# Projecting the next layer's keys, values and queries inside the feed-forward turns

## The chip, the cores and the metric

The kernel runs as one program on the 8 cores of one Trainium2 chip. Each core computes its own 512 rows of the result; what it needs of the others it computes itself, so the cores don't talk to each other. The metric is the device time in microseconds of the slowest core, the median of several runs.

## The reference

Two blocks with adaptive layer norms. Almost all that matters here is the first block's mixer, four layers over all 4096 tokens of 256 channels (kept by every core, since each layer sums over all tokens):

```python
for i in range(4):
    residual = x
    q, k, v = x @ Wq[i] + bq[i], x @ Wk[i] + bk[i], x @ Wv[i] + bv[i]
    Q, K = elu(q) + 1, elu(k) + 1
    KV, Ksum = sum over tokens of K * v, sum over tokens of K
    V = Q * KV / (Q * Ksum + 1e-6)
    a = gelu(gelu(V @ Wo[i] + bo[i]))
    x = layernorm(a + residual) * ln1_s[i] + ln1_b[i]
    residual = x
    f = gelu(gelu(x @ W1[i] + b1[i]) @ W2[i] + b2[i])     # 256 -> 1024 -> 256
    x = layernorm(f + residual) * ln2_s[i] + ln2_b[i]
```

After it come a mixture of eight experts, a gated linear attention and a routed feed-forward. In the fourth layer and behind it a core works only on a window of 832 tokens (its 512 and 320 ahead of them), but the fourth layer's sums still run over all 4096.

## The kernel before, in words

Activations lie with channels on the partitions (two chunks of 128) and tokens along the free axis. Each product of float32 is made of three matmuls in a reduced form: high weights by high data, low weights by high data, high weights by low data. So every activation is split: a copy to the reduced form (the high part), and a subtraction on GpSimd (POOL) for the low part. Weights are split in the same way, on ScalarE (high, `whi`) and GpSimd (low, `wlo`), from staging buffers that DMAs fill.

`setup` normalises the input and loads the first weights. `layers` then runs the four layers. Its tokens are cut in 8 tiles of 512 (`FULL_TILES`); the last layer's window is cut in 320 and 512. Every engine has its own list of instructions, written in a fixed order, and waits on semaphores that others raise. In each layer:

- The projection stage is a list of units, `units(L)`: seven tiles' keys and values ("kv"), two tiles' queries ("q"), the eighth tile's kv, then the other six q. A kv unit is 24 matmuls of 512 columns, a q unit 12, each with its own split of the input (`high` on VectorE, `xa_l` on GpSimd). ScalarE takes four `Relu`s and one `Exp` per unit (L616, L617, L619), VectorE the rest of elu and the sums over tokens (`project`, L945 to L965). The last kv gives `tot` (L963), the sums on which all that follows depends.
- `prologue(L)` takes tile 0 through the attention: `value` (VectorE: denominator L976, reciprocal L978, product L980, a chunk of 128 channels at a time), the product with `Wo` (`product_a`), two gelus (`gelus_a`), the residual sum (`sum_a`), transposes to token rows (`tokens_a`), statistics, the deviation on GpSimd (L219), normalisation (L212), transposes back (`channels_a`), and the scaling on ScalarE (`evac_norm_a`, L649 and L650). Six q units stand between these steps. In the last layer, which has two q units only, none stands there.
- `turn(L, j)`, one for each tile: the feed-forward of tile j (eight first products of six matmuls, `hidden(n)` on ScalarE twice for value and high part, `h_l` on GpSimd, eight second products), and between these the attention of tile j+1 (`product_a`, `tokens_a`, `channels_a`), the `value` of tile j+2 on VectorE and the second norm of tile j−1 (`tokens_b`, `channels_b`).

The next layer's projection stage begins when the last turn's products have ended, and the second norm of the last tile is closed within its first units. The eight banks of PSUM are divided by hand: 0 and 1 for first products, 2 and 3 for second products, 4 and 5 for the attention, 6 and 7 for the second norm; the projection stage uses 0 to 5.

The order in one turn of TensorE before:

```python
at_product, at_tokens, at_channels = (3, 5, 7) if j == 0 else (0, 4, 6)
for n in range(FC + 2):
    if n < FC:
        first_product(n)
    if n >= 2:
        second_product(n - 2)
    ...
```

## Time and profile before

| what | us |
|---|---|
| median of 3 runs | 1666.45 (1666.13 to 1666.9) |
| span of the profiled execution, slowest core | 1670.0 (cores: 1658.5 to 1670.0) |
| TensorE (PE) matmuls busy | 1391.2, 83% |
| VectorE (DVE) busy | 1032.4, 62% |
| ScalarE (ACT) busy | 913.7, 55% |
| GpSimd (POOL) busy | 782.6, 47% |

A profile is one execution, taken on the slowest of the cores. Times in it count from the span's start. Ends of matmuls are modelled and overlap the next, so the distance from one start to the next is what a matmul costs. "Clock" is the TensorE clock that was granted in a stretch, as a share of full speed.

### The profile page before, as it was taken

How to read it: one execution, taken by the hardware profiler on the slowest of the kernel's cores; microseconds unless marked ns; L12 is line 12 of the kernel's file. 1: busy time of each engine (PE TensorE's matmuls, PEld its weight loads, DVE VectorE, ACT ScalarE, POOL GpSimd, SP SyncE). 2: the span in 40 equal slices, each digit the busy share in tenths (PEclk: the TensorE clock that was granted, in tenths of full speed). 3: DMA queues.
4: the chain of work that ended last, by engine and by line, in shares of the span. 5: the costliest groups of instructions: out<-in, count | busy, mean ns of one | idle time of the engine just before them, and what ended most of it. 6: DMA issues, size and time to landing. Idle time of an engine off the chain costs nothing. (4 is left out here: it accounts for less than half of the span.)

```text
span 1670.0 us, 20938 instructions; the slowest of 8 cores (1658.5 to 1670.0 us)
## 1 busy us (share of the span) xinstructions
PE 1391.2 (83%) x6246; PEld 1113.3 (67%) x6246; DVE 1032.4 (62%) x1701; ACT 913.7 (55%) x1381; POOL 782.6 (47%) x515
## 2 busy tenths in 40 slices
PE   6886999998987999988868999988565899965496
PEld 6664777776756777776646777776464787754274
DVE  6598676743797666644896666627843566745311
ACT  2567556665576565655676556655444676633211
POOL 2564554545653545555644454455323675325111
PEclk9997999999877899999979999999887899977598
DMA  6110000000200000000100000000210435030000
GB/s 197 51 57 1 1 1 1 1 1 2 60 16 1 0 1 1 1 1 13 56 9 1 1 1 1 1 1 26 76 49 1 133 102 152 26 111 19 0 1 13
DMA packets 16084, 49.50 MB, mean 30 GB/s; under 512 B 1236, under 2 KB 6748, under 8 KB 12904
## 3 DMA queue, kind: packets, MB, share of 16 engines
q1 hardware_dynamic: 15976, 48.17, 9.6%
q8 instruction: 54, 0.88, 0.2%
q14 instruction: 54, 0.44, 0.1%
HBM read 47.61 MB, written 0.55 MB: 29 GB/s over the span
## 5 line engine op out<-in xcount | busy, mean ns | idle before, releaser
L560 POOL TENSOR_TENSOR h_l<-hf,h_h 128x512 fp32r<-128x512 f32 (+1 forms) x208 | 275.1, 1328 | 236.8 <-ACT h_h L695 236.5
L692 ACT ACTIVATE hf<-ps,prm 128x512 f32<-128x512 f32 (+1 forms) x208 | 142.5, 685 | 311.9 <-PE ps L124 226.0
L119 PE MATMUL ps<-xa_h,whi 128*128 128x512 f32 x360 | 155.4, 432 | 38.1 <-DVE neg L956 21.7
L119 PE MATMUL ps<-x_h,whi 128*128 128x512 f32 (+1 forms) x416 | 174.2, 419 | 15.5 <-ACT x L650 8.5
L517 POOL TENSOR_TENSOR xa_l<-xcur,xa_h 128x1024 fp32r<-128x1024 f32 (+1 forms) x58 | 145.1, 2507 | 74.5 <-DVE xa_h L899 71.2
L120 PE MATMUL ps<-x_h,wlo 128*128 128x512 f32 (+1 forms) x416 | 166.5, 400 | 0.0
L857 PE MATMUL ps<-h_h,whi 128*128 128x512 f32 (+1 forms) x416 | 165.1, 397 | 0.0
L858 PE MATMUL ps<-h_h,wlo 128*128 128x512 f32 (+1 forms) x416 | 163.9, 394 | 0.0
L120 PE MATMUL ps<-xa_h,wlo 128*128 128x512 f32 x360 | 152.0, 422 | 0.0
L978 DVE RECIPROCAL V<-V 128x512 f32<-128x512 f32 (+1 forms) x44 | 145.1, 3299 | 5.2 <-DVE V L976 0.9
L695 ACT ACTIVATE h_h<-ps,prm 128x512 fp32r<-128x512 f32 (+1 forms) x208 | 141.7, 681 | 0.0
L616 ACT ACTIVATE pos<-ps,prm 128x512 f32<-128x512 f32 (+1 forms) x116 | 79.5, 685 | 103.2 <-PE ps L124 93.1
L124 PE MATMUL ps<-x_l,whi 128*128 128x512 f32 (+1 forms) x416 | 133.9, 404 | 1.9 <-DVE x_l L997 1.0
L861 PE MATMUL ps<-h_l,whi 128*128 128x512 f32 (+1 forms) x416 | 131.2, 397 | 5.1 <-POOL h_l L560 5.0
L124 PE MATMUL ps<-xa_l,whi 128*128 128x512 f32 x360 | 122.5, 424 | 11.8 <-POOL xa_l L517 11.8
L119 PEld LDWEIGHTS ps<-xa_h,whi 128*128 128x128 f32 x360 | 75.5, 210 | 62.5 <-issue 46.3
L119 PEld LDWEIGHTS ps<-x_h,whi 128*128 128x128 f32 x416 | 81.2, 195 | 38.7 <-issue 25.2
L528 POOL TENSOR_TENSOR v_l<-V,v_h 128x512 fp32r<-128x512 f32 (+1 forms) x44 | 63.5, 1445 | 85.7 <-ACT v_h L633 85.7
L124 PEld LDWEIGHTS ps<-x_l,whi 128*128 128x128 f32 x416 | 79.4, 196 | 26.2 <-issue 10.7
L861 PEld LDWEIGHTS ps<-h_l,whi 128*128 128x128 f32 x416 | 76.9, 191 | 28.4 <-issue 14.0
L124 PEld LDWEIGHTS ps<-xa_l,whi 128*128 128x128 f32 x360 | 72.2, 205 | 34.8 <-issue 19.9
L857 PEld LDWEIGHTS ps<-h_h,whi 128*128 128x128 f32 x416 | 80.6, 194 | 16.7
(321 smaller groups left out, 3259.2 us busy)
## 6 DMA issues: line engine op xcount, KB each, us to landing
xcur<-in_wmoe SPq DMA_DIRECT2D x10, 1024.0 KB, 6.0
wide<-in_wmoe SPq DMA_DIRECT2D x6, 1024.0 KB, 5.1
stage_b<-in_wl SPq DMA_DIRECT2D x16, 320.0 KB, 3.0
xt<-in_x SPq DMA_DIRECT2D x8, 512.0 KB, 7.8
stage_b<-in_wl SPq DMA_DIRECT2D x16, 256.0 KB, 2.7
xcur<-in_wf SPq DMA_DIRECT2D x4, 1024.0 KB, 10.7
wide<-in_wmod SPq DMA_DIRECT2D x2, 1536.0 KB, 13.7
stage_a<-in_wl SPq DMA_DIRECT2D x4, 768.0 KB, 5.8
```

What stands on the lines that cost most here:

```text
L119: pe.matmul(out, wh, mh, start=start and i == 0, stop=False)
L120: pe.matmul(out, wl, mh, start=False, stop=False)
L124: mm = pe.matmul(out, wh, ml, start=False, stop=stop and i == k - 1)
L517: pool.tensor_tensor(xa_l[:, i % 2, :, 0:w], xcur[:, :, a:a + w], xa_h[:, i % 2, :, 0:w].bitcast(F32), ALU.subtract).then_inc(s["xa_l_s"], 1)
L560: pool.tensor_tensor(h_l[:, n % R_HH, 0:w], hf[:, n % R_HF, 0:w], h_h[:, n % R_HH, 0:w].bitcast(F32), ALU.subtract).then_inc(s["h_l_s"], 1)
L616: act.activation(pos[:, i % 2, c, 0:w], ps[:, bank, 0:w], ACT.Relu, bias=vec(L, bias, c))
L692: act.activation(hf[:, n % R_HF, 0:w], ps[:, n % R_BANK, 0:w], ACT.Gelu_apprx_tanh, bias=vec(L, "b1", n))
L695: act.activation(h_h[:, n % R_HH, 0:w], ps[:, n % R_BANK, 0:w], ACT.Gelu_apprx_tanh, bias=vec(L, "b1", n)).then_inc(s["h_s"], 1)
L857: pe.matmul(ps[:, 2 + c, 0:w], wh, h_h[:, n % R_HH, 0:w], start=n == 0, stop=False)
L858: pe.matmul(ps[:, 2 + c, 0:w], wl, h_h[:, n % R_HH, 0:w], start=False, stop=False)
L861: mm = pe.matmul(ps[:, 2 + c, 0:w], weight(whi, W_2, n, D, c), h_l[:, n % R_HH, 0:w], start=False, stop=n == FC - 1)
L978: dve.reciprocal(out, out).then_inc(s["rec_s"], 1)
```

## The change

Tokens are cut in nine tiles, the same in all layers: 320, seven of 512, and 192 (`TILES`). The first layer's projection is a stage of its own (`first`), one tile after another with keys, values and queries. From the second layer on, turn j (j ≥ 2) of the layer before projects tile j−2: the split of the tile, keys, values and, for most tiles, queries. A short `border` stands between two layers: the last two tiles' keys and values, some queries, and the close of the last tile's second norm. `prologue` has no projection units left on TensorE. The queries of the last tile, and in two layers of tile 5, are finished in it by ScalarE and VectorE.

Within a turn the order is new too: the last two second products of a tile come in the next turn, between its first products; the attention product of tile j+2 comes at the end of turn j; `tokens_a` and `channels_a` come earlier, `tokens_b` and `channels_b` later. The last tile's second norm uses banks 4 and 5, since the projections use 6 and 7 (keys, then values, in the same banks) and 4 and 5 (queries). Weights are staged in pieces of 512 columns through four slots in place of two larger buffers, and their splits are spread over `border`, `prologue` and the turns. Positive and negative halves of elu have one buffer for keys and one for queries, where units took turns with two.

The core of the diff:

```diff
-FULL_TILES = tuple((t * T, T) for t in range(NT))
-WINDOW_TILES = ((0, HALO), (HALO, T))
+LAST_W = N - WIN - (N - WIN) // T * T
+TILES = ((0, HALO),) + tuple((HALO + t * T, T) for t in range((N - HALO) // T)) + ((N - LAST_W, LAST_W),)
+NL = len(TILES)
+WINDOW_TILES = TILES[:2]
...
+        IN_TURN = ((), (0, 1, 2, 3, 4), (0, 1, 2, 3, 4), (0, 1))
...
         @block.scalar
             def turn(L, j):
...
+                if j and j + 1 < n_t:
+                    gelus_a(L, j + 1)
                 for n in range(FC):
                     hidden(n)
+                    if n == 0 and j == 0:
+                        v_high(L, 1, 1)
+                    if n == 1:
+                        if j:
+                            gelu_f2(L, j - 1)
+                        else:
+                            gelus_a(L, 1)
+                    if n == (1 if j else 3) and j + 2 < n_t:
+                        v_high(L, j + 2, 0)
+                    if n == 2 and more and j >= 2:
+                        relus(L + 1, "k", j - 2)
+                        at_end = j == END and j - 2 in Q_ORDER[L + 1]
+                        if at_end:
+                            relus(L + 1, "q", j - 2)
+                        if j - 3 in IN_TURN[L + 1]:
+                            exps(L + 1, "q", j - 3)
+                        exps(L + 1, "k", j - 2)
+                        if at_end:
+                            exps(L + 1, "q", j - 2)
+                    if n == (2 if j else 5) and j + 1 < n_t:
+                        evac_a(L, j + 1)
+                    if n == (3 if j else 4) and j + 2 < n_t:
+                        v_high(L, j + 2, 1)
+                    if n == 5 and more and j - 2 in IN_TURN[L + 1]:
+                        relus(L + 1, "q", j - 2)
+                    if n == 7 and j:
+                        evac_b(L, j - 1)
...
         @block.tensor
+            def border(L):
+                more = L < LAYERS - 1
+                for n in (FC - 2, FC - 1):
+                    second_product(L - 1, END, n)
+                keys(L, END - 1)
+                tokens_b(L - 1, END)
+                if more:
+                    queries(L, END - 1)
+                values(L, END - 1)
+                channels_b(L - 1, END)
+                keys(L, END)
+                values(L, END)
+                if more:
+                    queries(L, END)
+                    queries(L, 5)
             def prologue(L):
...
                 product_a(L, 0)
                 tokens_a(L, 0)
                 channels_a(L, 0)
             def turn(L, j):
...
+                for n in range(FC):
+                    first_product(L, j, n)
                     if n >= 2:
+                        second_product(L, j, n - 2)
+                    elif j:
+                        second_product(L, j - 1, FC - 2 + n)
+                    if n == 1 and j == 0:
+                        product_a(L, 1)
+                    if n == (1 if j else 3) and j + 1 < n_t:
+                        tokens_a(L, j + 1)
+                    if more and j >= 2:
+                        if n == 2:
+                            keys(L + 1, j - 2)
+                            if j == END and j - 2 in Q_ORDER[L + 1]:
+                                queries(L + 1, j - 2)
+                        if n == 3:
+                            values(L + 1, j - 2)
+                        if n == 4 and j - 2 in IN_TURN[L + 1]:
+                            queries(L + 1, j - 2)
+                    if n == (2 if j else 5) and j + 1 < n_t:
+                        channels_a(L, j + 1)
+                    if n == 5 and j:
+                        tokens_b(L, j - 1)
+                    if n == 7:
+                        if j:
+                            channels_b(L, j - 1)
+                        if j + 2 < n_t:
+                            product_a(L, j + 2)
...
         @block.vector
+            def border(L):
+                more = L < LAYERS - 1
+                split_high(L, split_of(L, END - 1, "k"))
+                sum_b(L - 1, END)
+                measure_b(L - 1, END)
+                norm_b(L - 1, END)
+                key_value(L, END - 1)
+                split_high(L, split_of(L, END, "k"))
+                if more:
+                    query(L, END - 1)
+                key_value(L, END)
+                if more:
+                    split_high(L, split_of(L, 5, "q"))
             def prologue(L):
                 value(L, 0, 0)
+                if L < LAYERS - 1:
+                    query(L, END)
                 value(L, 0, 1)
+                if 0 < L < LAYERS - 1:
+                    query(L, 5)
                 value(L, 1, 0)
                 sum_a(L, 0)
+                measure_a(L, 0)
+                denominator(L, 1, 1)
                 norm_a(L, 0)
+                quotient(L, 1, 1)
                 rest_a(L, 0)
+                product(L, 1, 1)
             def turn(L, j):
+                n_t, more = len(tiles(L)), L < LAYERS - 1
+                if j + 2 < n_t:
+                    value(L, j + 2, 0)
+                if more and j >= 2:
+                    split_high(L + 1, split_of(L + 1, j - 2, "k"))
+                if j + 1 < n_t:
+                    sum_a(L, j + 1)
+                    measure_a(L, j + 1)
+                if j + 2 < n_t:
+                    denominator(L, j + 2, 1)
+                if j + 1 < n_t:
+                    norm_a(L, j + 1)
+                if j:
+                    sum_b(L, j - 1)
+                if j + 2 < n_t:
+                    quotient(L, j + 2, 1)
+                    product(L, j + 2, 1)
+                if more and j - 3 in IN_TURN[L + 1]:
+                    query(L + 1, j - 3)
+                if more and j >= 2:
+                    key_value(L + 1, j - 2)
+                    if j == END and j - 2 in Q_ORDER[L + 1]:
+                        query(L + 1, j - 2)
+                if j + 1 < n_t:
+                    rest_a(L, j + 1)
+                if j:
+                    measure_b(L, j - 1)
+                    norm_b(L, j - 1)
```

`tokens_b(L, t)` for t from 1 on also waits until `key_value` of the next layer's tile t−1 has read bank 6; `queries` of a tile in a turn wait for `evac_a`; the `denominator` of tile t waits until `product_a` of tile t−1 has ended (except for tile 1, which has a buffer of its own).

## Rows read from the trace of the kernel before

**Rows 1.** Busy time by stretch: us, engines (instructions), granted clock, DMA share, GB/s

```profile
core 4: us, PE busy (x) PEld busy (x) DVE busy (x) ACT busy (x) POOL busy (x), PEclk, DMA share, GB/s
...
158.00:402.00 244.00, 229.47 (x1069) 181.07 (x1068) 149.48 (x247) 142.53 (x223) 125.38 (x92) 0.99 0.00 1
402.00:516.00 114.00, 90.70 (x342) 71.11 (x341) 92.37 (x136) 76.98 (x108) 61.91 (x30) 0.81 0.11 28
```

**Rows 2.** Timeline of ScalarE, first hidden step of turns 0, 1, 2, 7; next layers

```profile
start us, us, engine line op out<-in xcount [idle before <-releaser]
...
162.07 0.69 ACT L692 ACTIVATE hf<-ps,prm 128x512 f32<-128x512 f32 x1
...
193.29 0.69 ACT L692 ACTIVATE hf<-ps,prm 128x512 f32<-128x512 f32 x1 [0.20 <-PE ps L124]
...
225.47 0.74 ACT L692 ACTIVATE hf<-ps,prm 128x512 f32<-128x512 f32 x1
...
377.55 0.74 ACT L692 ACTIVATE hf<-ps,prm 128x512 f32<-128x512 f32 x1
...
520.16 0.69 ACT L692 ACTIVATE hf<-ps,prm 128x512 f32<-128x512 f32 x1
...
885.13 0.69 ACT L692 ACTIVATE hf<-ps,prm 128x512 f32<-128x512 f32 x1
...
1225.65 0.53 ACT L692 ACTIVATE hf<-ps,prm 128x320 f32<-128x320 f32 x1 [2.45 <-PE ps L124]
```

**Rows 3.** Timeline of TensorE in turns: 512 columns, transposes, 320 columns

```profile
292.54 0.39 PE L857 MATMUL ps<-h_h,whi 128*128 128x512 f32 x1
292.77 0.39 PE L858 MATMUL ps<-h_h,wlo 128*128 128x512 f32 x1
...
300.05 1.04 PE L133 MATMUL ps<-ident,ga 128*128 128x128 f32 x8
...
1236.03 0.31 PE L119 MATMUL ps<-x_h,whi 128*128 128x320 f32 x1
1236.17 0.31 PE L120 MATMUL ps<-x_h,wlo 128*128 128x320 f32 x1
```

**Rows 4.** Groups by line: count, busy us, mean ns, idle before

```profile
L978 DVE RECIPROCAL V<-V 128x512 f32<-128x512 f32 (+1 forms) x44 | 145.1, 3299 | 5.2 <-DVE V L976 0.9
...
L517 POOL TENSOR_TENSOR xa_l<-xcur,xa_h 128x1024 fp32r<-128x1024 f32 (+1 forms) x58 | 145.1, 2507 | 74.5 <-DVE xa_h L899 71.2 <-ACT xa_h L666 3.2
...
L965 DVE SCALAR_TENSOR_TENSOR wide<-neg,pos 128x1024 f32<-128x1024 f32 (+1 forms) x26 | 55.7, 2140 | 2.8
...
L649 ACT ACTIVATE x_h<-ps,prm 128x512 fp32r<-128x512 f32 (+1 forms) x52 | 40.4, 778 | 24.6 <-PE ps L140 24.6
...
L899 DVE CAST xa_h<-xcur 128x1024 fp32r<-128x1024 f32 (+1 forms) x46 | 37.4, 820 | 51.7 <-PE ps L861 47.8 <-PEq L86 2.0 <-PE ps L124 1.9
...
L985 DVE TENSOR_TENSOR ga<-ga,xcur 128x1024 f32<-128x1024 f32 (+1 forms) x26 | 31.4, 1208 | 11.2 <-ACT ga L643 11.0 <-issue 0.3
```

**Rows 5.** Timeline, last layer: last keys' sums, `tot`, normalisation, first feed-forward matmul

```profile
1194.76 0.69 DVE L945 TENSOR_SCALAR neg<-neg 128x1024 f32<-128x1024 f32 x1 [1.43 <-ACT neg L619]
...
1199.46 0.19 DVE L963 TENSOR_REDUCE tot<-acc 128x4 f32<-128x32 f32 x1
...
1217.88 1.44 DVE L212 TENSOR_SCALAR ga<-ps,mv_a,rstd_a 128x256 f32<-128x256 f32 x3 [1.10 <-POOL rstd_a L219]
...
1223.55 0.61 PE L119 MATMUL ps<-x_h,whi 128*128 128x320 f32 x1 [2.60 <-ACT x L650]
```

**Rows 6.** Timeline of GpSimd and VectorE in the last layer's projection stage

```profile
1138.05 1.57 POOL L505 TENSOR_TENSOR wlo<-stage_b,whi 128x640 fp32r<-128x640 f32 x1 [3.43 <-ACT whi L624]
...
1138.18 1.98 DVE L949 SCALAR_TENSOR_TENSOR neg<-neg,pos 128x512 f32<-128x512 f32 x1
...
1140.10 0.68 DVE L949 SCALAR_TENSOR_TENSOR neg<-neg,pos 128x512 f32<-128x512 f32 x1
```

**Rows 7.** Timeline of ScalarE where it changes from gelu to exponential

```profile
1134.17 0.68 ACT L617 ACTIVATE neg<-ps,nprm 128x512 f32<-128x512 f32 x1
1134.92 1.28 ACT L619 ACT_TABLE_LOAD   x1
1136.21 1.06 ACT L619 ACTIVATE neg<-neg 128x1024 f32<-128x1024 f32 x1
```

More of the change, by code:

```diff
@@ L546, in prologue @@
                 v_low(L, 1, 0)
+                deviation_a(L, 0)
+                if L:
+                    low(L, 10)
+                    low(L, 11)
             def turn(L, j):
[L549 to L550 removed]
+                n_t, w, g = len(tiles(L)), width(j), g_of(L, j)
                 for n in range(FC):
[L552 to L558 removed]
@@ L576, in _ @@
+            for L in range(LAYERS):
+                border(L) if L else first()
+                prologue(L)
+                for j in range(len(tiles(L))):
+                    turn(L, j)
+            deviation_b(LAYERS - 1, len(WINDOW_TILES) - 1)
         @block.scalar
@@ L729, in _ @@
+            for L in range(LAYERS):
+                border(L) if L else first()
+                prologue(L)
+                for j in range(len(tiles(L))):
+                    turn(L, j)
+            gelu_f2(LAYERS - 1, len(WINDOW_TILES) - 1)
+            evac_b(LAYERS - 1, len(WINDOW_TILES) - 1)
         @block.tensor
         def _(pe):
-            def tokens_b(L, t):
-                g = L * NT + t
-                pe.wait_ge(s["y2_s"], g + 1)
-                wait(pe, s["evac_b"], g)
-                to_tokens(pe, ps, 6, f2, tiles(L)[t][1], ident).then_inc(s["tr_b"], 1)
@@ new lines, in first, with border @@
+            def first():
+                for t in range(NL):
+                    keys(0, t)
+                    values(0, t)
+                    queries(0, t)
+            def border(L):
+                more = L < LAYERS - 1
+                for n in (FC - 2, FC - 1):
+                    second_product(L - 1, END, n)
+                keys(L, END - 1)
+                tokens_b(L - 1, END)
+                if more:
+                    queries(L, END - 1)
[3 more added lines that the diff above has]
+                values(L, END)
+                if more:
+                    queries(L, END)
+                    queries(L, 5)
@@ L885, in _ @@
+            for L in range(LAYERS):
+                border(L) if L else first()
+                prologue(L)
+                for j in range(len(tiles(L))):
+                    turn(L, j)
+            last = len(WINDOW_TILES) - 1
+            for n in (FC - 2, FC - 1):
+                second_product(LAYERS - 1, last, n)
+            tokens_b(LAYERS - 1, last)
+            channels_b(LAYERS - 1, last)
         @block.vector
         def _(dve):
-            def high(L, i):
-                kind, t = units(L)[i]
-                a, w = (FULL_TILES if kind == "kv" else tiles(L))[t]
-                if i == 0:
-                    wait(dve, s["w2_mm"], FC * NT * L)
-                if i >= 2:
-                    dve.wait_ge(*products_of_unit(L, i - 2))
-                if kind == "kv" and L:
-                    dve.wait_ge(s["evac_b"], NT * (L - 1) + t + 1)
-                dve.tensor_copy(xa_h[:, i % 2, :, 0:w], xcur[:, :, a:a + w]).then_inc(s["xa_h_s"], 1)
@@ new lines, in measure_b, with norm_b, first @@
+            def measure_b(L, t):
+                g = g_of(L, t)
+                dve.wait_ge(s["tr_b"], g + 1)
+                statistics(dve, ps, 4 if t == END else 6, width(t), s["st_b"], s["ag_b"], s["var_b"], g + 1, m.stats_b, m.mv_b, m.veps_b, 1e-6)
+            def norm_b(L, t):
+                dve.wait_ge(s["rs_b"], g_of(L, t) + 1)
+                normalise(dve, ps, 4 if t == END else 6, width(t), yn_b, m.mv_b, m.rstd_b).then_inc(s["nm_b"], 1)
+            def first():
+                split_high(0, 0)
+                split_high(0, 1)
+                for t in range(NL):
+                    key_value(0, t)
+                    if t + 2 < NL:
+                        split_high(0, t + 2)
+                    if t < END:
+                        query(0, t)
@@ L1031, in turn @@
-                sum_b(L, norm)
-                if v is not None:
-                    value(L, v, 0)
-                norm_b(L, norm, normalised=False)
-                if attn is not None:
-                    sum_a(L, attn)
-                norm_b(L, norm, measured=False)
-                if attn is not None:
-                    norm_a(L, attn)
-                if v is not None:
-                    value(L, v, 1)
-                if attn is not None:
-                    rest_a(L, attn)
-            all_layers(project, prologue, turn, (close_sum, close_measure, close_norm))
+                n_t, more = len(tiles(L)), L < LAYERS - 1
@@ new lines, in turn @@
+                if more and j - 3 in IN_TURN[L + 1]:
[9 more added lines that the diff above has]
+                    norm_b(L, j - 1)
+            for L in range(LAYERS):
+                border(L) if L else first()
+                prologue(L)
+                for j in range(len(tiles(L))):
+                    turn(L, j)
@@ L1046, in layers @@
+            last = len(WINDOW_TILES) - 1
+            sum_b(LAYERS - 1, last)
+            measure_b(LAYERS - 1, last)
+            norm_b(LAYERS - 1, last)
     m.weights_room.close()
```

793 lines of the change are left out of this document (379 added, 414 removed).

## Prediction

> **What bounds the kernel now.** I read the share of each engine by stage first, then the times at which the turns start, then single instructions. In the feed-forward turns of a layer TensorE is busy 229 of 244 us at a granted clock of 0.99; in the projection stage between two layers it is busy 91 of 114 at 0.81, and there VectorE is the busiest with 92 [rows 1]. The whole chain from setup through four layers is serial, so each layer's period counts in full. The periods from the first turn of a layer to that of the next are 358.1, 365.0 and 340.5 us; the first two turns of a layer take 31.2 and 32.2 us, the five after them 30.4 each (377.55 − 225.47, over 5), and 142.6 lie between the start of the last turn and the next layer's first, of which 112 are the boundary [rows 2]. A turn is TensorE's: full-width matmuls start 0.23 us apart, those of 320 columns 0.15, eight transposes take 1.04 [rows 3]. 96 feed-forward matmuls and 12 of `Wo` are 24.7 us, 32 transposes 3.5, and about 1.2 goes in the four changes between the two kinds: 29.4 of 30.4. So the turns have no room on TensorE; the room is in the projection stage, where its 288 matmuls need 66 us.
>
> **What moves.** The projection of a tile is 36 matmuls (24 for keys and values, 12 for queries), 8.2 us at 0.228. In layers 1 and 2, tiles 0 to 6 are projected in turns 2 to 8 of the layer before, tiles 7 and 8, and the queries of tile 5, in `border`. Every removed microsecond of the stage must be set against 8.2 us added to a turn that is already full.
>
> **A full merged turn (3 to 5).** I walk it from the end of the preceding `product_a`. VectorE does `value` for one half (0.5 + 3.35 + 0.75 and two links: 5.1), `split_high` (0.7) and `sum_a` (1.2), so `sum_a` ends at 7.0; TensorE reaches `tokens_a` at 5.5 and waits 1.7. Then: second step 9.8, `keys` 11.2 to 13.9, `channels_a` (VectorE's `norm_a` ends at 13.6, no wait) to 15.2, `values` 18.0 to 20.8, `queries` to 26.2. ScalarE after the third `hidden` has four `relus` (to 15.3; 0.68 each), a table load, two exponentials (to 18.8), `evac_a` (to 21.9), a table load back and the fourth `hidden` (to 24.6), which TensorE needs at 26.2: hidden. VectorE has `sum_b`, the rest of `value`, `query` and `key_value` by 25; `tokens_b` needs that at 29.0: hidden, with 4 us to spare. `measure_b`, the deviation on GpSimd and `norm_b` end at about 35.6, where `channels_b` stands at 35.8: just hidden. The turn ends at 39.8 = 30.4 + 8.2 + 1.2 [rows 4, 5, 7]. It can hardly go under 30.4 + 8.2 = 38.6; above, the VectorE chain may slip by the delays of rival 2.
>
> **All turns of layer 0 or 1.** Turn 0 has only 320 columns and 19 us of matmuls and transposes, but a chain holds it: its inputs wait for `product`, `v_high` behind the first `hidden` and `v_low` behind `h_l` (to 5.4), and at the slow clock after the prologue eight more matmuls end it at about 8; only then `value` of tile 2 (5.1, its `wo_mm` wait names tile 1), then `sum_a` (to 14.1), transposes, `measure_a`, deviation, `norm_a` (to 20.6), then the second `quotient` and `product` (to 24.9). ScalarE's queue has `v_high` of that second half ahead of the sixth `hidden` and `evac_a`, so they end at 26.6 and 29.6; `product_a` of tile 2 follows: 32.5. Turn 1, not merged but with the same order, 32.7. Turn 2 is merged with the 320-column tile: 39.8 − 36 × 0.08 = 36.9. Turns 3 to 5: 119.4. Turn 6 (its `product_a` is 192 wide) 38.4. Turn 7 (no queries, no `product_a`) 31.6. Turn 8, 192 columns: TensorE has 23.5 us of work, but ScalarE does eight `relus`, two exponentials and two table loads between two `hidden` (to 18.6), `tokens_b` then waits for `key_value` (20.4), and `measure_b`, deviation and `norm_b` of a full tile follow: 28.9. Sum 320.4. For 192 columns no row has a price; the spacing lies between half of 0.148 and 0.15, and I take 0.112, a little over the line through 320 and 512 (0.095); the bounds move a layer of 144 such matmuls by −5 and +5.
>
> **Border and prologue.** From the last `channels_b` of turn 8: `evac_b` 1.6, `split_high` to 2.5, low part on GpSimd (2.4) to 5.1, keys of tile 7 to 8, `relus` to 9.4, table load and exponential to 11.7, `key_value` (4.7) to 16.5; that stands ahead of `split_high` of tile 8 on VectorE, whose keys then need the same chain at 192 columns: sums complete at 23.1 [rows 4, 5, 7]. TensorE has only some 15 us of work in it. What follows is shown: in layer 3 from `tot` to the first feed-forward matmul at 320 columns 23.9 us pass, with nothing to fill them [rows 5]. Before, layers 0 to 2 filled this with six query units; now only `query` of tile 8 and tile 5 stand in it, and they push `value(1,0)`, and so `sum_a`, back by 3. So 26.9, and the boundary 50.0.
>
> Period of layers 0 and 1: 320.4 + 50.0 = 370.4, against 358.1 and 365.0: +12.3 and +5.4. Layer 2 feeds layer 3, which wants queries of two tiles only: three turns lose 2.4 each, turn 7 0.3 and turn 8 4.1, sum 308.8; its border ends at 22.6, prologue 23.9: 355.3 against 340.5: +14.8.
>
> **Layer 0's own projection.** It stays a stage, a tile now costing `relus` (2.7), exponential (1.1) and `key_value` (4.7) in a loop over one buffer, 8.7 us with links, VectorE and TensorE (8.2) just under it. The second tile's sums end near 70 (an estimate: the stage begins at 50, and the chain fills twice), six more tiles of 8.7 and the narrow one (4.7) end them at 126.6; a prologue of 25.4 gives 152. Before, the turns began at 158 [rows 1]: −6, with −10 and 0 as its bounds. The window layer's turn 0 loses the wait in which its own `product_a` came late: −2. The weight pieces (512 columns each, through four slots) cost ScalarE and GpSimd as much as before and land long before use; their cover is the prologue's idle time, where each of eight pieces would cost 0.6.
>
> **Sum.** 1670.0 − 6 + 12.3 + 5.4 + 14.8 − 2 = 1694.5 us of span; the runs shown lie 3.5 under the profiled span, so 1691.
>
> **Rule against row.** A change between exponential and gelu is a load of 1.28 us with 0.08 idle before it and the next instruction right behind [rows 7]; merged turns have two each, 21 turns in all, where a layer had two. The Trainium skill ("ScalarE: Activation LUTs", What ACT_TABLE_LOAD costs) adds a drain of about 1380 ns to every such change; the rows here show no such idle time, and by the page the sum would be some 24 us more.
>
> **Rivals.**
> 1. *The turns run at TensorE's pace, and it gets faster.* The chain in turn 0 (32.5 against 20), that of turn 8 (28.9 against 23.5) and the wait at `tokens_a` (1.7 in six turns) close: 28 us a layer, 84 in all, 1607. It needs a third of that to turn the sign; at half it gives 1649. For it: the order of the turns of before left TensorE only 1.0 of 30.4 idle. Against: the two waits are queue orders, with durations that rows give. Chance 0.26; another 0.06 that both meet within 0.2%.
> 2. *VectorE and GpSimd hold each other up.* A VectorE subtraction and sum of 0.68 us took 1.98 while a GpSimd instruction of 1.57 ran [rows 6]; the last instruction of `query` averaged 2.14, though it has the elements of a 1.21 `sum_a` [rows 4]. A merged turn brings `split_high`, `minus`, `key_value` and `query` beside GpSimd's ten `h_l` and `v_l` and the low part. VectorE's chain has 0 to 4 us to spare; if it slips past, each of some 18 turns costs 2 more: 1727. The Trainium skill ("SBUF — State Buffer", Who interferes with whom) says that the two share a port pair and the second fully blocks; the trace agrees. Chance 0.12.
> 3. *The table change holds ScalarE for 2.7 us, not 1.3.* Then the fourth `hidden` of a merged turn ends at 27.4, TensorE wants it at 26.2: 1.2 us in 20 turns, 24 us, 1715. Against: the 0.08 of idle time. Chance 0.04.
> 4. My forecast, a net cost of about 10 us for each of three layers: 0.52, its own range 1672 to 1712.
> That the change doesn't take effect is not possible, since the order is written out.
>
> **How the numbers follow.** Slower by over 0.2% (about what a measurement of this kernel can tell from no change): 0.52 + 0.12 + 0.04 = 0.68; within 0.06; faster 0.26. The range takes rival 1 down to somewhat beyond its half and rival 2 to most of its price: 1640 to 1724. The likeliest, 1691, is the prediction.
>
> **What would show it.** In the profile after: hidden-layer starts 39 to 41 us apart in turns 3 to 5 (38.5 or less: rival 1; 42 and more, with `tokens_b` or `channels_b` waiting for VectorE: rival 2); turn 0 of layers 0 to 2 over 30 us with `evac_a` far behind `channels_a`; 48 to 52 us between the last transposes of turn 8 and the next layer's first feed-forward matmul, with TensorE at 1.2 GHz, the lower of its two levels, for much of it; the first turn of layer 0 at about 152 to 156; two table loads per merged turn with no idle time about them. The prediction is wrong if the boundary is under 40 us or turn 0 under 25: then the saving of 62 us on a boundary (112 to 50) outweighs the 75 added to eight turns of 245.

## The result, and the profile after

The changed kernel takes 1770.85 us (median of 4 runs, 1769.66 the fastest), the kernel before 1666.68 beside it: a ratio of 1.061, with a 95% interval of 1.0567 to 1.0652. It is slower, as forecast, but by 104 us and not by 25, and lies outside the range of 1640 to 1724. Some executions of any kernel here are slower, with a lower granted clock on the cores of one die (1863.21 and 1716.79 among these); the ratios and intervals leave them out, the medians in this text are over all runs.

ScalarE's timeline, the first hidden step of turns 0, 1, 2 and 7 of layer 0 and of the first turn of the next layers, against [rows 2]:

```profile
221.43 0.53 ACT L718 ACTIVATE hf<-ps,prm 128x320 f32<-128x320 f32 x1 [2.39 <-PE ps L128]
...
254.96 0.67 ACT L718 ACTIVATE hf<-ps,prm 128x512 f32<-128x512 f32 x1
...
287.61 0.67 ACT L718 ACTIVATE hf<-ps,prm 128x512 f32<-128x512 f32 x1
...
478.05 0.69 ACT L718 ACTIVATE hf<-ps,prm 128x512 f32<-128x512 f32 x1
...
593.18 0.53 ACT L718 ACTIVATE hf<-ps,prm 128x320 f32<-128x320 f32 x1 [2.45 <-PE ps L128]
...
964.48 0.53 ACT L718 ACTIVATE hf<-ps,prm 128x320 f32<-128x320 f32 x1 [2.45 <-PE ps L128]
...
1321.16 0.53 ACT L718 ACTIVATE hf<-ps,prm 128x320 f32<-128x320 f32 x1 [2.45 <-PE ps L128]
```

The periods are 371.8, 371.3 and 356.7 us, where 370.4, 370.4 and 355.3 were forecast: 3.7 too many in all. After the last of these rows come 446.9 us of a span of 1768.1, where before had 444.4: 4.6 more than my sum had. But the first row stands at 221.43, where before had 162.07: 59 us late, where I had 6 early. So 65 of the 74 us by which the sum missed the span (1694.5 to 1768.1) lie ahead of the first turn, in layer 0's own projection stage.

Busy time by stretch, after: layer 0's own projection; its prologue; its nine turns; its last turn and boundary with layer 1 (against [rows 1]):

```profile
core 3: us, PE busy (x) PEld busy (x) DVE busy (x) ACT busy (x) POOL busy (x), PEclk, DMA share, GB/s
50.00:194.00 144.00, 88.34 (x324) 71.05 (x324) 55.59 (x107) 63.30 (x96) 37.35 (x18) 0.81 0.07 22
194.00:219.00 25.00, 6.18 (x26) 4.86 (x24) 19.86 (x24) 8.53 (x16) 5.45 (x5) 0.61 0.03 10
...
219.00:509.00 290.00, 269.98 (x1293) 219.88 (x1294) 177.32 (x323) 193.49 (x298) 138.56 (x103) 0.98 0.01 4
509.00:593.00 84.00, 55.82 (x275) 47.79 (x274) 51.86 (x86) 46.74 (x83) 33.59 (x27) 0.79 0.09 29
```

In the first stretch no engine is busy for two thirds of the time: 144 us for 324 matmuls. That suggests a ring of waits: each engine waits for another, and the last for the first. The waits of this stretch:

```profile
engine line waited for: us in total, times, longest us
POOL wlo L495 <- ACT whi L596: 100.0, 8, 13.4
DVE neg_k L980 <- ACT neg_k L616: 72.0, 9, 8.7
PEld ps L128 <- issue: 57.8, 9, 7.3
ACT pos_k L609 <- PE ps L128: 56.0, 16, 6.1
PE ps L128 <- POOL xa_l L502: 27.8, 5, 6.9
PE ps L128 <- POOL x_l L502: 26.7, 4, 6.9
```

The ring is read in the timeline of one tile:

```profile
96.37 0.68 ACT L610 ACTIVATE neg_q<-ps,nprm 128x512 f32<-128x512 f32 x1
97.14 1.06 ACT L619 ACTIVATE neg_q<-neg_q 128x1024 f32<-128x1024 f32 x1
98.10 0.61 ACT L596 ACTIVATE whi<-stage 128x512 fp32r<-128x512 f32 x1
...
98.86 1.26 POOL L495 TENSOR_TENSOR wlo<-stage,whi 128x512 fp32r<-128x512 f32 x1 [13.01 <-ACT whi L596]
...
100.08 3.32 POOL L502 TENSOR_TENSOR x_l<-xcur,x_h 128x1024 fp32r<-128x1024 f32 x1
...
103.55 1.19 PE L128 MATMUL ps<-x_l,whi 128*128 128x512 f32 x2 [6.92 <-POOL x_l L502]
```

`first` of GpSimd is `split_low(0, t)` and then `low(0, 3 + t)`, the low half of a weight piece. This waits for ScalarE's `high(0, 3 + t)` (L596), which ScalarE reaches behind eight relus and two exponentials of tile t. So GpSimd stands for 13.01 us, and only then makes the low half of tile t+1's input (L502), which the fifth matmul of that tile's keys needs. TensorE waits 6.92 us there (54.5 us in the nine tiles), ScalarE waits for TensorE, and the ring closes at about 17.5 us a tile (the same wait ends at 86.00 and at 103.55). Nothing in this ring is long work: what holds it is the place of one instruction in a queue, as the first three experiments show.

Of the other steps of the prediction: hidden-layer starts in turns 3 to 5 are 39.2 to 39.3 us apart (39.8 forecast), turn 0 takes 33.5 (32.5), turn 1 32.6 (32.7), turn 2 36.9 (36.9), turns 6 and 7 35.9 and 31.2 (38.4 and 31.6), turn 8 with the boundary 84.0 (78.9). The boundary itself, from the last transposes of turn 8 to the next layer's first feed-forward matmul, takes 53.9 us, where 48 to 52 was named. The exponential's table is changed like this, 0.02 us behind the relu and 0.02 ahead of the exponential, as in [rows 7]:

```profile
520.80 0.68 ACT L610 ACTIVATE neg_q<-ps,nprm 128x512 f32<-128x512 f32 x1
521.50 1.28 ACT L616 ACT_TABLE_LOAD   x1
522.80 1.06 ACT L616 ACTIVATE neg_k<-neg_k 128x1024 f32<-128x1024 f32 x1
```

In the last layer, against [rows 5], the sums are complete at 1294.99 + 0.19 and the first feed-forward matmul starts 23.9 us later, exactly as before:

```profile
1294.99 0.19 DVE L994 TENSOR_REDUCE tot<-acc 128x4 f32<-128x36 f32 x1
...
1319.07 0.61 PE L123 MATMUL ps<-x_h,whi 128*128 128x320 f32 x1 [2.60 <-ACT x L646]
```

### The profile page after: what moved, and what is told of

Its sections match the earlier page's. It is cut to its first block and busy times, and to the rows that moved or that the text cites. A ratio compares the mean times of both kernels' runs of the same rounds, so it can differ in the third digit from the quotient of the medians.

```text
span 1768.1 us, 22593 instructions; the slowest of 8 cores (1760.2 to 1768.1 us)
## 1 busy us (share of the span) xinstructions
PE 1417.6 (80%) x6726; PEld 1163.9 (66%) x6726; DVE 978.7 (55%) x1786; ACT 979.5 (55%) x1537; POOL 732.4 (41%) x541
## 5 line engine op out<-in xcount | busy, mean ns | idle before, releaser
L549 POOL TENSOR_TENSOR h_l<-hf,h_h 128x512 fp32r<-128x512 f32 (+2 forms) x232 | 279.4, 1206 | 447.3 <-ACT h_h L721 446.8
L718 ACT ACTIVATE hf<-ps,prm 128x512 f32<-128x512 f32 (+2 forms) x232 | 148.2, 639 | 199.7 <-PE ps L128 178.9
L123 PE MATMUL ps<-x_h,whi 128*128 128x512 f32 (+2 forms) x528 | 211.4, 403 | 30.9 <-ACT h_h L721 13.2
L124 PE MATMUL ps<-x_h,wlo 128*128 128x512 f32 (+2 forms) x528 | 203.4, 388 | 0.0
L128 PE MATMUL ps<-x_l,whi 128*128 128x512 f32 (+2 forms) x528 | 163.5, 393 | 28.5 <-POOL x_l L502 28.5
L884 PE MATMUL ps<-h_h,whi 128*128 128x512 f32 (+2 forms) x464 | 174.8, 379 | 3.3 <-ACT f L655 3.3
L885 PE MATMUL ps<-h_h,wlo 128*128 128x512 f32 (+2 forms) x464 | 173.8, 377 | 0.0
L1020 DVE RECIPROCAL V<-V 128x512 f32<-128x512 f32 (+2 forms) x50 | 145.8, 2916 | 3.3 <-DVE V L1014 0.5
L721 ACT ACTIVATE h_h<-ps,prm 128x512 fp32r<-128x512 f32 (+2 forms) x232 | 147.4, 635 | 0.0
L888 PE MATMUL ps<-h_l,whi 128*128 128x512 f32 (+2 forms) x464 | 137.0, 377 | 0.0
```

Source lines behind the costliest of these rows:

```text
L123: pe.matmul(out, wh, mh, start=start and i == 0, stop=False)
L124: pe.matmul(out, wl, mh, start=False, stop=False)
L128: mm = pe.matmul(out, wh, ml, start=False, stop=stop and i == k - 1)
L549: pool.tensor_tensor(h_l[:, n % R_HH, 0:w], hf[:, n % R_HF, 0:w], h_h[:, n % R_HH, 0:w].bitcast(F32), ALU.subtract).then_inc(s["h_l_s"], 1)
L718: act.activation(hf[:, n % R_HF, 0:w], ps[:, n % R_BANK, 0:w], ACT.Gelu_apprx_tanh, bias=vec(L, "b1", n))
L721: act.activation(h_h[:, n % R_HH, 0:w], ps[:, n % R_BANK, 0:w], ACT.Gelu_apprx_tanh, bias=vec(L, "b1", n)).then_inc(s["h_s"], 1)
```

## The experiments

**One queue's order (e1).** The changed kernel; in GpSimd's `first`:

```
-                for t in range(NL):
-                    split_low(0, t)
-                    low(0, 3 + t)
+                split_low(0, 0)
+                for t in range(NL):
+                    if t + 1 < NL:
+                        split_low(0, t + 1)
+                    low(0, 3 + t)
```

> The changed kernel, with one thing reordered: on GpSimd, in layer 0's own projection stage, the low half of tile t+1 is taken before the low half of the weight piece that has to wait for ScalarE, instead of behind it. My theory: the stage takes 17.3 us a tile because GpSimd's queue stands at the weight piece, whose high half ScalarE makes only after the four relus and two exponentials of the tile, and the keys of the next tile stand behind that. Then a tile falls to 9.5 to 11 us (ScalarE's or VectorE's own work), the stage to about 70 to 90 us less in its middle seven tiles times 6.9 to 7.5, and the kernel is 50 to 65 us faster than the changed one, 1706 to 1721. Rival: the stage is bound by VectorE's and ScalarE's work and the single buffers between them (one pair of relu results each for keys and queries); then the waits only move and the kernel stays within 10 us of 1771.

Measured: 1708.6 us, ratio to before 1.025 (1.0234 to 1.0267): 62 us less than the changed kernel, from two instructions of GpSimd swapped, within the 50 to 65 expected. Its stage, and the prologue behind it:

```profile
core 7: us, PE busy (x) PEld busy (x) DVE busy (x) ACT busy (x) POOL busy (x), PEclk, DMA share, GB/s
50.00:130.00 80.00, 72.07 (x324) 58.33 (x324) 64.02 (x106) 62.88 (x99) 36.67 (x18) 1.00 0.14 40
130.00:156.00 26.00, 6.80 (x25) 5.51 (x26) 20.25 (x28) 7.29 (x13) 5.46 (x5) 0.53 0.04 10
```

The same 324 matmuls now take 80 us and TensorE is busy for 72 of them, at full clock; the sums of layer 0 are complete at 130.3 (194.0 after the change; 126.6 was forecast).

**The other end of the same wait (e2).** GpSimd's order as changed; in ScalarE's `first`, `high(0, 3 + t)` moved from behind to ahead of the relus and exponentials of tile t:

```
                 for t in range(NL):
+                    high(0, 3 + t)
                     for kind in "kq":
                         relus(0, kind, t)
                         exps(0, kind, t)
-                    high(0, 3 + t)
```

> The changed kernel, with the other end of the same wait moved: ScalarE makes the high half of the weight piece as the first thing of a tile in layer 0's own projection stage, instead of behind the tile's relus and exponentials; GpSimd's order is untouched. My theory (GpSimd's queue waits for ScalarE's high half, nothing of GpSimd's own) gives nearly the same gain as moving GpSimd's instruction, 45 to 65 us off 1771, perhaps a few us less as each weight copy now stands ahead of the relus. Rival, that GpSimd's own work between two tiles is what is too long: no gain beyond 10 us, as GpSimd does the same work in the same order.

Measured: 1711.0 us, 1.0273 (1.0246 to 1.0300), 60 less than the changed kernel (45 to 65 expected). GpSimd does the same work in the same order and yet costs nothing: what it lost was the wait, not its own time.

**The converse, in the kernel before (e3).** There GpSimd's low half of a weight piece belongs to the unit before the one in hand. Here it is made the unit's own, in layer 0:

```
-                if i and units(L)[i - 1][0] == "kv":
+                if L == 0:
+                    if kind == "kv":
+                        split_rest(L, t)
+                elif i and units(L)[i - 1][0] == "kv":
                     split_rest(L, units(L)[i - 1][1])
```

> The kernel before, with the converse: in layer 0 GpSimd takes the low half of a weight piece at the end of the unit it is handed out in, directly behind the low half of the tile's attention input, so that it waits for ScalarE within the unit, as the changed kernel does; in the kernel before that piece's low half comes one unit later. Nothing else is changed. My theory (a late high half on ScalarE holds GpSimd's queue and so the next tile's products): the eight units of layer 0 that hold a weight piece grow by 5 to 6 us each, the kernel is 30 to 50 us slower than 1666.7. Rival, that the turns of key and query work in one tile are what cost in the changed kernel: no change beyond 3 us.

Measured: 1699.1 us, 1.0188 (1.0171 to 1.0205): 32 us slower (30 to 50 expected). The sums are complete at 151.7 instead of 119.2. The waits of layer 0's stage (50 to 150 us), first the kernel before, then e3:

```profile
DVE neg L945 <- ACT neg L619: 12.5, 4, 9.0
...
POOL wlo L505 <- ACT whi L624: 8.1, 4, 4.9
```

```profile
POOL wlo L505 <- ACT whi L627: 54.9, 8, 7.2
ACT pos L619 <- PE ps L124: 47.1, 14, 5.9
...
PE ps L124 <- POOL xa_l L517: 30.6, 9, 5.0
```

The same three waits as in the changed kernel, brought about without any of its merged turns: 30.6 us of TensorE's wait, 32.5 in the stage.

**Queue orders in the turns (e5).** e1, and in it three moves: VectorE's `sum_a` ahead of `product(j + 2, 0)` and `split_high`; `query(L, 5)` out of the prologue into turn 0; ScalarE's `v_high(2, 1)` in turn 0 behind the sixth `hidden` and `evac_a`.

```
                 if j + 2 < n_t:
-                    value(L, j + 2, 0)
-                if more and j >= 2:
-                    split_high(...)
+                    denominator(L, j + 2, 0)
+                    quotient(L, j + 2, 0)
                 if j + 1 < n_t:
                     sum_a(L, j + 1)
+                if more and j >= 2:
+                    split_high(...)
+                if j + 2 < n_t:
+                    product(L, j + 2, 0)
...
-                    if n == (3 if j else 4) and j + 2 < n_t:
+                    if n == (3 if j else 5) and j + 2 < n_t:
                         v_high(L, j + 2, 1)
```

> The kernel with GpSimd's order mended in layer 0's stage (e1, 1708.6 us), and the queue orders inside the turns changed, with no work added or removed. VectorE: the sum with the residual ahead of the product of tile j+2's first half and ahead of the attention input's high part (it stood 1.2 to 2.0 us behind them while TensorE waited at its transposes); the elu of tile 5's queries out of the prologue into turn 0. ScalarE: in turn 0 the copy of the second half of tile 2's quotient behind the sixth hidden activation and the evacuation of tile 1. My theory (rival 1 of the prediction in its lesser part: these waits are queue orders and close): turn 0 falls from 33.5 to 29 to 31, turn 1 by 1, each of some 17 merged turns by 1.0 to 1.4, the two prologues by 2 to 2.6: 25 to 38 us in all, 1671 to 1684. Rival: the turns are at TensorE's pace plus the latency between its two kinds of instruction, and the waits move to the next place in the turn (the evacuation, the second transposes): less than 12 us gained, over 1697.

Measured: 1688.7 us, 1.0069 (1.0028 to 1.0111), 20 less than e1 and between what the theory and the rival give. The kernel before took 1677.1 beside this run and e6, where it took 1667.3 beside e1, so for these two the times say more than the ratios. Turn 0 fell from 33.4 to 28.3, and from the sums to the first hidden step of layers 1 and 2 it took 28.8 in place of 31.3, both as the theory had it; but a full merged turn fell only from 39.2 to 39.1. There the rival was right. What TensorE waits for in one full merged turn (turn 4 of layer 0) of e5:

```profile
engine line waited for: us in total, times, longest us
PE ps L144 <- DVE ga L217: 1.3, 1, 1.3
PE ps L137 <- DVE ga L1038: 0.2, 1, 0.2
```

The first wait of the turn has gone from 1.4 to 0.2 and the second one, at the transposes back, has come up in its place: between the two lies a fixed chain of statistics, deviation and normalisation.

**The boundary's order (e6).** e5, with the last tile's input ahead of tile 7's keys on VectorE and its evacuation ahead of tile 7's query relus on ScalarE; the queries of tiles 7 and 8 into the prologue. The core of it:

```
 # ScalarE, border
                 high(L, 4)
-                if more:
-                    relus(L, "q", END - 1)
                 evac_b(L - 1, END)
                 if more:
+                    relus(L, "q", END - 1)
                     exps(L, "q", END - 1)
 # VectorE, border
-                key_value(L, END - 1)
                 split_high(L, split_of(L, END, "k"))
-                if more:
-                    query(L, END - 1)
+                key_value(L, END - 1)
                 key_value(L, END)
```

> e5 with the boundary of layers 1 and 2 reordered as well: ScalarE evacuates the last tile of the layer before ahead of tile 7's query relus; VectorE takes the last tile's high part before it works on tile 7's keys and values, whose 4.7 us stood ahead of it, and the elus of the queries of tiles 7 and 8 go behind the first tile's values into the prologue, where TensorE waits anyway. Theory (the boundary is one chain through VectorE, and work taken off the chain shortens it by its full length): the sums are complete 2 to 3 us earlier and the first feed-forward product follows them within 24 to 25 us, so that each of the two such boundaries is 3 to 6 us shorter and layer 3's 2 to 3: 8 to 14 us below e5. Rival: ScalarE's queue, which now holds two more table changes in the prologue, takes the place of the wait: within 3 us of e5 or slower.

Measured: 1702.9 us, 1.0165 (1.0114 to 1.0217): 14 slower than e5. The rival had the sign and a part of the cause: of the 14 us, 2.5 in each of the two prologues come between the sums and the first hidden step (31.3 us against 28.8), where the queries of tiles 7 and 8 and their table changes now stand. The rest, some 3 us at each of three boundaries, comes ahead of the sums, and this neither theory had. ScalarE's and VectorE's timeline of e6 at the first boundary:

```profile
480.49 0.61 ACT L598 ACTIVATE whi<-stage 128x512 fp32r<-128x512 f32 x1
484.08 0.92 ACT L665 ACTIVATE xcur<-ps,prm 128x192 f32<-128x192 f32 x2 [2.98 <-PE ps L144]
484.89 0.69 ACT L611 ACTIVATE pos_q<-ps,prm 128x512 f32<-128x512 f32 x1
```

```profile
485.10 0.36 DVE L976 CAST xa_h<-xcur 128x384 fp32r<-128x384 f32 x1 [4.33 <-ACT xcur L665]
485.38 0.69 DVE L982 TENSOR_SCALAR neg_k<-neg_k 128x1024 f32<-128x1024 f32 x1
```

The evacuation that was put first needs the transposes of `channels_b`, and these stand on TensorE behind tile 7's queries and values, in a queue that e6 did not touch. So ScalarE stood for 2.98 us, VectorE for 4.33 with all of tile 7's keys behind it. It is the same error as the one in the prediction: a step moved past others in one queue, and its producer's place in another queue not looked up.

**The remaining waits in turns 0, 1 and 8 (e7).** e5, with the transposes back in turns 0 and 1 one hidden chunk later, and in turn 8 tile 7's second normalisation earlier. TensorE's part of it:

```
-                    if n == (2 if j else 5) and j + 1 < n_t:
+                    if n == (6 if not j and n_t > 2 else 5 if not j else 3 if j == 1 else 2) and j + 1 < n_t:
                         channels_a(L, j + 1)
-                    if n == 5 and j:
+                    if n == (4 if j == END else 5) and j:
                         tokens_b(L, j - 1)
```

> e5 with three more queue orders changed, no work added or removed. Turn 1: the transposes back to channels of tile 2 one hidden chunk later (TensorE waited 3.2 us there), with ScalarE's evacuation behind them; turn 0 likewise (2.2 us); turn 8: ScalarE does the keys' exponential ahead of the query relus, TensorE and GpSimd take tile 7's second normalisation one or two chunks earlier, and VectorE does it ahead of the elu of tile 6's queries (TensorE waited 3.1 us there). Theory (a wait of TensorE in a turn is paid in full, since all the turns are otherwise at its pace): turn 1 falls by 2.5 to 3 us, turn 0 by 1 to 2, turn 8 by 2 to 3, each three times (turn 8 too), 15 to 24 us in all below e5's 1685 of span, that is 1661 to 1670 beside 1670 for the kernel before: the merged kernel just reaches the kernel before. Rival: the same 19 to 20 us of matmuls behind the wait make the next wait longer (the evacuation and the low half come later, and turn 2 and the boundary take back what is won): under 8 us in all.

Measured: 1676.6 us, 1.0046 (1.0028 to 1.0063): 12 less than e5. Turn 1 fell from 33.6, 35.3 and 34.3 to 30.8, 31.2 and 31.3, nearly what a turn of before takes; turn 0 hardly moved. The last turn with the boundary (medians of the eight cores) fell from 81.8 to 80.0 us and from 81.3 to 79.8 into layers 1 and 2, but rose from 74.9 to 76.9 into layer 3. So the gain was short of the 15 to 24 expected.

**Table changes ahead of their waits (e8, e9).** e8 is e7 with ScalarE changing its table while it would wait anyway, and turn 1 one chunk further:

```
+            def load_table(f):
+                act.activation(warm[:], m.prm[:, 0:1], f)
...
                 gelu_f2(L - 1, END)
+                load_table(ACT.Exp)
                 relus(L, "k", END - 1)
```

> e7 (1676.6 us) with two edits. First, a one-column exponential or gelu of ScalarE on a spare tile, placed where ScalarE is about to wait for TensorE, so that the change of its table (1.28 us each in the trace) is made during the wait: ahead of the query and key relus of turn 8 and of tile 7, and ahead of the first gelu of the prologue. Second, in turn 1 the transposes to tokens, the deviation, the transposes back and the evacuation go one hidden chunk further back (TensorE waited 1.7 us at the first of them). Theory: each change of table lies on the one chain of the boundary, right behind a wait, so its time is saved nearly in full: 1.1 to 1.3 us at three places in each of three boundaries and once in layer 0, and 1.5 in turn 1 of three layers: 10 to 16 us less than e7, 1660 to 1667, that is at or just under the kernel before. Rival: VectorE's queue, not ScalarE's, ends each step of the boundary; then the tables give nothing and only turn 1's 4 to 5 us come.

> The kernel before with the same trick at the one place where its trace shows a wait of ScalarE ahead of a table change on the chain: a one-column exponential right behind the last gelu of a layer, ahead of the relus of the next layer's first unit. It tells whether what the table trick wins is a gain of the merged kernel or of either. Theory: 1.28 us earlier in the first unit of three layers, of which some is taken back, since the stage is held by VectorE's queue later on: 2 to 4 us less, within 0.3% of 1667. Rival: nothing, as VectorE (92 of 114 us busy) has the slower chain there.

e8 measured 1670.4 us, 1.0023 (1.0001 to 1.0045), 6 less than e7, where 10 to 16 were expected. No run has one of its two edits alone, but the traces tell them apart. By the medians of the eight cores turn 1 of layers 0 to 2 took 30.4, 31.8 and 30.6 us (e7: 30.8, 30.8 and 31.2), so its edit gave nothing in all. The last turn with the boundary fell by 2.2, 1.0 and 2.7. This gain lies ahead of the sums; behind them, where the change to gelu was moved, layers 1 and 2 still take 28.7 us to the first hidden step (e7: 28.8).

e9 measured 1671.1, 1.0015 (1.0001 to 1.0030), a little over the kernel before and not under it. Its last turn with the stage behind took 143.1, 142.7 and 124.4 us (before: 142.9, 142.7 and 125.6, medians), and each other turn was 0.1 to 0.3 us longer for a reason that no run shows. So in the stage of before the trick gives nothing in two layers of three and about a microsecond in the last. That this is because VectorE, busy for 92 of 114 us [rows 1], holds the stage there fits, but was not tested. ScalarE's timeline of e8:

```profile
462.68 0.73 ACT L661 ACTIVATE f<-ps,prm 128x192 f32<-128x192 f32 x2
463.43 1.28 ACT L602 ACT_TABLE_LOAD   x1
464.72 0.20 ACT L602 ACTIVATE warm<-prm 128x1 f32<-128x1 f32 x1
466.81 0.69 ACT L615 ACTIVATE pos_k<-ps,prm 128x512 f32<-128x512 f32 x1 [1.88 <-PE ps L128]
```

**GpSimd out of VectorE's way at the boundary (e10).** e8, with the low halves of pieces 5 to 7 taken from between the chain's steps and put behind `v_low(L, 0, 0)` and `v_low(L, 0, 1)`, and that of 9 behind the deviation, where 10 and 11 stand. Part of it:

```
                 low(L, 4)
                 split_low(L, split_of(L, END, "k"))
-                low(L, 5)
-                low(L, 6)
...
                 v_low(L, 0, 0)
+                if L:
+                    low(L, 5)
+                    low(L, 6)
                 v_low(L, 0, 1)
```

> e8 (1670.4 us) with GpSimd's work at the boundary of two layers moved: the low halves of weight pieces 5 to 11, which ran beside VectorE's elus and products on the chain, go behind the first v_low instructions, where VectorE makes quotients; ScalarE's high half of piece 9 goes behind the gelus; in turn 8 the low half of piece 3 goes behind the last hidden chunk. No work is added or removed. It tests rival 2 of the prediction (VectorE and GpSimd hold each other up) at the boundary alone: in e8's trace the second sum of tile 8's keys took 1.42 us beside such a piece and 0.36 without, the products of tile 0 1.45 and 0.55, while quotients took 2.15 and 3.35 us with and without one beside them. Theory: each of three boundaries is 2 to 4 us shorter, 6 to 12 us in all, 1659 to 1664, just faster than the kernel before. Rival: the pieces only collide with other instructions, or arrive late for the first feed-forward products: within 3 us of e8, or slower.

Measured: 1670.8 us, 1.0001 (0.9980 to 1.0022): no difference from the kernel before or from e8 that this measurement can tell. Turn 8 with the boundary did get shorter: 75.9, 76.8 and 73.4 us, medians of the eight cores, where e8 has 77.8, 78.8 and 74.2. Of this, 1.5 us in each of layers 1 and 2 lie between the sums and the first hidden step (27.2 against 28.7). But turn 0 took 29.0 where e8 had 28.0, in layers 0 and 2, so that the median span is 1661.0 against 1663.3; and the time is the slowest core's, 1668.7 here. On that core (6) the first two turns of each layer took 29.3 to 29.6 and 31.8 us, where the lowest on other cores are 28.0 and 30.3. Whether the move is a gain stays open.

## Why the prediction was wrong, point by point

**What bounds it; the merged turn.** Right. A full merged turn takes 39.2 us against 39.8; its floor of 38.6 (30.4 + 8.2) was not reached by any reordering tried (39.0 the least). VectorE's slack in it held.

**Turns 0, 1, 2, 7, and the chain in turn 0.** Within about 1 us each. Turn 6 was 2.5 shorter than forecast; the sum of turns 0 to 7 is 287.8 against 291.5.

**Turn 8 and the boundary.** 84.0 against 78.9. The price taken for 192 columns, 0.112 us, was right (0.11 in the trace). From the last transposes (537.16) to the complete sums (561.93) it took 24.8 us, 23.1 forecast, and from there to the first feed-forward matmul 29.15 where I had 26.9. Part of both is VectorE's instructions beside GpSimd's weight pieces (the second sum of tile 8's keys took 1.43 us and the first 0.36; see the last section), which I had priced in rival 2 and not in this chain. The turns' 3.7 go the other way, so that the first period misses by 1.4.

**Layer 0's own projection.** This is the step that failed: "a tile now costing `relus` (2.7), exponential (1.1) and `key_value` (4.7) in a loop over one buffer, 8.7 us with links". It took 17.5. I walked ScalarE's, VectorE's and TensorE's queues and left out GpSimd's, with the sentence that the weight pieces "cost ScalarE and GpSimd as much as before"; in busy time that is little (GpSimd is busy for 37 of the stage's 144 us with everything it does), but the piece's low half had moved from one unit behind to the unit in hand, ahead of the next tile's input. e1 and e2 remove that wait from either end (62 and 60 us), e3 brings it into the kernel before (32 us). With it removed the stage takes 80 us, some 9 a tile, and the first hidden step comes 4.3 us earlier than before, where I had 6 and bounds of 0 and 10. With this step mended the sum is 16 us short of the measured span: 1694.5, with 1.7 for this term, 9.8 for e1's three periods (374.1, 375.5, 356.3) and 4.8 for the rest of the program, is e1's span of 1710.8. One term rests on a row of one core: the 365.0 us of layer 1 before are core 4's, whose turns 0 and 1 took 32.7 and 34.8 us there; six of the eight cores took 31.2 or 31.3 and 32.2, and 358 for the layer, so layer 1's true cost is nearer to layer 0's.

**The rivals.** Rival 1 (the chains in turns 0 and 8 and the wait at `tokens_a` close, 28 us a layer) did not come by itself. By hand, e5 and e7 close part of it, 32 us in all, over three layers. Of the wait at `tokens_a` in the full merged turns nothing was to be had, since the wait behind it takes over. Rival 2 did not lengthen the turns, but it did the boundary, in GpSimd's weight pieces. Rival 3 is refuted: 1.28 us of load with 0.02 on either side, and no wait of TensorE at the fourth hidden step of a full merged turn. The boundary took 54 us (24.8 and 29.15) where before took 112, so the saving was 58 and not 62, against 70 us more in the turns of layer 0 (245.8 us before, 315.7 up to the last transposes of turn 8).

**How far the merging itself goes.** With every queue order mended that I found, the merged kernel equals the kernel before (1.0001, 0.9980 to 1.0022). Before, the stage between two layers kept TensorE busy for 91 of 114 us [rows 1], so what could be won there was 23 us of idle time and what the lower clock (0.81) costs; the 66 us of matmuls taken out of it nearly all come back in turns that have no room. None of these kernels beats the kernel before beyond its interval.

## What to carry to other kernels

When a step is moved, write down for every instruction that it issues what stands ahead of it in its own queue, what it waits for, and where that producer stands in its queue; do this for the engine that is least busy too. A stretch in which no engine is busy for more than two thirds, and each waits for the next, can be a ring of queue orders: look for the longest wait of the idlest engine, as here 100 us of GpSimd's, and see what stands behind it. And before moving work out of a stage, see how much of that stage its engine stood idle or ran at the lower clock: that, not the stage's length, is what can be won.

## What the runs showed of the hardware

**Which VectorE instructions GpSimd delays.** VectorE's and GpSimd's timelines of e1 at the first boundary:

```profile
497.56 0.36 DVE L985 SCALAR_TENSOR_TENSOR neg_k<-neg_k,pos_k 128x192 f32<-128x192 f32 x1
...
497.85 1.42 DVE L985 SCALAR_TENSOR_TENSOR neg_k<-neg_k,pos_k 128x192 f32<-128x192 f32 x1
```

```profile
497.65 1.40 POOL L495 TENSOR_TENSOR wlo<-stage,whi 128x512 fp32r<-128x512 f32 x1 [2.03 <-ACT whi L598]
```

Two like instructions of 192 columns, 0.36 us and 1.42: the second starts 0.20 behind GpSimd's instruction and ends just behind it, at 499.27 against 499.05. In e8 a reciprocal of VectorE ran beside two such pieces (494.17 to 497.52, the pieces from 496.47) and took its usual 3.35 us; the pieces took 3.03, where 3.6 would be the time had they been held to its end (an estimate: 1.05 and the 2.58 of two such pieces in e10). The Trainium skill ("SBUF — State Buffer", Who interferes with whom) says that the later of two instructions waits until the other has ended, and counts among VectorE's only those with two inputs in SBUF or in a mode of two ports; these rows agree: the sum with two inputs waited for GpSimd's piece, the reciprocal with one input and the pieces beside it did not wait for each other.

**The clock at the boundary.** In e6 the keys of tile 7 came out of TensorE 2.56 us apart (its two `pos_k` relus start at 474.04 and 476.60), in e1 1.41 apart, for the same six matmuls, which start 0.43 us apart in e6 and 0.23 in e1. Over just this stretch the granted clock was 0.51 in e6 (471.5 to 476.6) and 1.00 in e1 (480.2 to 483.0), that is the lower and the higher level. Over 14 us around it the difference is small, 0.76 and 0.80, so what counts is where the lower level falls:

```profile
466.00:480.00 14.00, 10.80 (x46) 8.70 (x47) 2.91 (x9) 6.41 (x10) 3.29 (x2) 0.76 0.01 2
```

```profile
474.00:488.00 14.00, 13.31 (x57) 11.13 (x57) 5.46 (x11) 8.13 (x13) 3.47 (x3) 0.80 0.00 1
```

It differs between the cores of one run too: in e10's layer 0, turns 0 and 1 took 29.3 and 31.8 us on core 6, at 0.89 and 0.95, and 28.0 and 30.3 on core 0, at 0.98 and 1.00. A difference of a few microseconds between two of these kernels, as between e8 and e10, can be of this kind.
